# The product of turned probabilities and values in f16 halves, three passes in place of f32

**Profiler page.** The page is one execution under the profiler, slowest core; times in us unless marked ns, Lnnn a source line. Parts: engine busy times, 40 slices in busy tenths (PEclk is TensorE's granted clock), DMA queues, the critical chain, the costliest instruction groups (busy, mean ns, idle before and its releaser), DMA issues.

```text
span 368.7 us, 7021 instructions; the slowest of 8 cores (363.3 to 368.7 us)
## 1 busy us (share of the span) xinstructions
PE 324.6 (88%) x2206; PEld 259.5 (70%) x2206; DVE 258.6 (70%) x879; ACT 237.4 (64%) x616; POOL 214.7 (58%) x263
## 2 busy tenths in 40 slices
PE   8419937886999998989999999989999999999975
PEld 8307723554889786857788877868877887888863
DVE  3583166589698979896787765878697779765341
ACT  1413136396697778776977667948785868856450
POOL 2475469789788778885365634874764645423030
PEclk9765586699899999999999999999999999999999
DMA  6993008203200200041003000000000000000000
GB/s 188 322 317 115 0 0 292 110 0 108 66 0 2 60 0 2 1 130 44 2 0 116 0 3 0 3 0 3 2 2 0 2 2 2 2 14 3 14 13 17
DMA packets 5716, 18.02 MB, mean 49 GB/s; under 512 B 528, under 2 KB 2704, under 8 KB 5168
## 3 DMA queue, kind: packets, MB, share of 16 engines
q1 hardware_dynamic: 5680, 17.57, 14.6%
HBM read 17.05 MB, written 0.52 MB: 48 GB/s over the span
## 4 chain that ended last, share of the span: by engine, by line
PE 62%; DVE 19%; ACT 9%; issue 5%; DMA 3%; POOL 1%; SPq 0%; DVEq 0%; ACTq 0%; POOLq 0%
PE proj L1043 17%; PE context L1122 12%; PE proj L1221 8%; PE score L1043 6%; PE turn L1107 6%; PE proj L1211 4%; DVE prob L835 3%; DMA wst<-wqkv 3%; PE proj L1077 2%; DVE wof L875 2%; PE turn L1154 2%; DVE ss L780 2%; ACT pt L659 1%; DVE ctx_f L802 1%; DVE st L812 1%
## 5 line engine op out<-in xcount | busy, mean ns | idle before, releaser
L459 POOL TENSOR_SCALAR prob<-prob,rden 128x256 f32<-128x256 f32 x64 | 31.3, 489 | 99.9 <-DVE rden L845 92.4
L659 ACT ACTIVATE pt<-turn 128x512 f32<-128x512 f32 x64 | 38.0, 593 | 49.9 <-PE turn L1107 49.9
L434 POOL TENSOR_TENSOR rot<-y,tabc 128x512 f32<-128x512 f32 x36 | 46.2, 1284 | 17.5 <-DVE y L775 15.4
L835 DVE SCALAR_TENSOR_TENSOR prob<-marked,es 128x160 f32<-128x160 f32 (+3 forms) x64 | 49.3, 770 | 0.0
L1122 PEld LDWEIGHTS context<-pt,cvf 128*128 128x128 f32 x256 | 36.5, 193 | 15.4 <-ACT pt L659 8.3
L1122 PE MATMUL context<-pt,cvf 128*128 128x128 f32 x256 | 40.6, 281 | 7.4 <-ACT pt L659 4.1
L1043 PE MATMUL proj<-wch,xnh 128*128 128x512 f16 x112 | 45.7, 408 | 0.6 <-DVE y L775 0.5
L1043 PE MATMUL proj<-wcl,xnh 128*128 128x512 f16 x112 | 45.5, 406 | 0.0
L1043 PE MATMUL proj<-wch,xnl 128*128 128x512 f16 x112 | 45.3, 404 | 0.0
L1122 PE MATMUL context<-pt,vf 128*128 128x128 f32 x256 | 39.1, 275 | 0.0
L1107 PE MATMUL turn<-cs,prob 128*128 128x128 f32 x256 | 38.4, 273 | 0.0
(11 more groups left out here) (145 smaller groups left out, 835.4 us busy)
## 6 DMA issues: line engine op xcount, KB each, us to landing
wst<-wqkv SPq DMA_DIRECT2D x12, 512.0 KB, 6.9
qkb_in<-qkb SPq DMA_DIRECT2D x4, 512.0 KB, 8.3
wof<-wo SPq DMA_DIRECT2D x1, 2048.0 KB, 12.4
stage<-w1t SPq DMA_DIRECT2D x1, 1024.0 KB, 15.2
stage<-w3t SPq DMA_DIRECT2D x1, 1024.0 KB, 19.7
stage<-w2t SPq DMA_DIRECT2D x1, 1024.0 KB, 6.4
sml<-small SPq DMA_DIRECT2D x1, 840.5 KB, 12.3
wof<-x SPq DMA_DIRECT2D x1, 512.0 KB, 4.3
```

The lines of the kernel that those rows point to most:

```text
L434: pool.tensor_tensor(to, of, over_heads(tabc[:, tab, :]), ALU.mult).then_inc(rot_parts, 1)
L459: pool.tensor_scalar(prob[:, h, C:W], prob[:, h, C:W], rden[:, h, 1:2], 1.0, ALU.mult, ALU.mult).then_inc(p_ready, 1)
L659: act.activation(pt[:, i, :], T[i][:, :], ACT.Copy).then_inc(pt_ready, 1)
L835: dve.scalar_tensor_tensor(prob[:, h, 0:ns], marked[:, i, 0:ns], 0.5 * PICKED, es[:, i, 0:ns], ALU.is_ge, ALU.mult, accum_out=den[:, i, 0: ...
```

**Starting point.**

| | before |
|---|---|
| median of 3 runs, us | 368.48 (368.0 to 370.12) |
| profiled execution, us | 370.46, span of its slowest core 368.7 |
| spans of the 8 cores, us | 363.3 to 368.7 |
| granted TensorE clock, mean of a core | 0.935 to 0.953 |
| TensorE busy | 324.6 us (88%), 2206 matmuls |
| VectorE busy | 258.6 us (70%), 879 instructions |
| ScalarE busy | 237.4 us (64%), 616 instructions |
| GpSimd busy | 214.7 us (58%), 263 instructions |
| chain of work that ended last | TensorE 62%, VectorE 19%, ScalarE 9% |

**Reference program.**

```
xn = layernorm(x)                                   # x: (4, 1024, 256)
q  = rope(rmsnorm(xn @ Wq + bq))                    # 16 heads of 128
entries = softmax-weighted sums of 4 rows each      # 256 compressed rows
ck, cv = rope(rmsnorm(entries @ Wk + bk)), entries @ Wv + bv
sc = mask(q . ck / sqrt(128));  pw = softmax over the 8 largest scores
ctx_sparse = sum pw * cv[picked]
lk, lv = rope(rmsnorm(xn @ Wlk + blk)), xn @ Wlv + blv
pl = softmax(mask(q . lk / sqrt(128)))              # window: own 128 rows and the 128 before
ctx_local = pl @ lv
s = (ctx_sparse + ctx_local) * 0.5 @ Wo + bo
g = silu(fwht(silu(xn @ W1.T) * (xn @ W3.T)) @ W2.T)
out = x + s * g
```

**Patch.** The values, the compressed values and the turned probabilities are kept as two f16 tiles each, a high and a low half, instead of one f32 tile. ScalarE's evictions write the high halves (`vh`, `pth`). VectorE subtracts the high half from the PSUM bank into the low half (`values_low`, in the order of the step's jobs; `turned_low`, last in the step), and it is VectorE's instruction that now signals `v_done` and `pt_ready`. The compressed values get two more VectorE instructions, once. The product becomes twelve f16 matmuls (high x high, high x low, low x high for each of four tiles) in place of four in f32.

```diff
--- before.py
+++ after.py
@@ -182,7 +182,7 @@
 
         qh, ql = sb("qh", [P, 2, HG, P], F16), sb("ql", [P, 2, HG, P], F16)
         kh, kl = sb("kh", [P, HG, KVR], F16), sb("kl", [P, HG, KVR], F16)
-        vf = sb("vf", [P, KT, HG, D], F32)
+        vh, vl = sb("vh", [P, KT, HG, D], F16), sb("vl", [P, KT, HG, D], F16)
         YB, SB, FB, RB = 3, 2, 4, 4
         y = sb("y", [P, YB, HG, D], F32)
         sq = sb("sq", [P, SB, HG, D], F32)
@@ -221,7 +221,7 @@
         c_y, c_sq, c_t1, c_t2 = (scrap(n).rearrange(by_tile, e=ET) for n in ("y", "sq", "t1", "t2"))
         c_s, c_r = scrap("s"), scrap("r")
         ckh, ckl = sb("ckh", [P, C], F16), sb("ckl", [P, C], F16)
-        cvf = sb("cvf", [P, C // P, D], F32)
+        cvh, cvl = sb("cvh", [P, ET, D], F16), sb("cvl", [P, ET, D], F16)
 
 
         sloc = sb("sloc", [P, 2, 2 * P], F32)
@@ -229,9 +229,10 @@
         es = sb("es", [P, 2, C], F32)
         st = sb("st", [P, 2, 10], F32)
         nm = sb("nm", [P, 2, 2], F32)
+        c_v = marked[:, 0, :].rearrange("p (e d) -> p e d", e=ET)
         den, rden = sb("den", [P, 2, 2], F32), sb("rden", [P, 4, 2], F32)
         prob = sb("prob", [P, 4, W], F32)
-        pt = sb("pt", [P, 2, W], F32)
+        pth, ptl = sb("pth", [P, 2, W], F16), sb("ptl", [P, 2, W], F16)
 
 
         hid = sb("hid", [P, FC, HW], F32)
@@ -293,6 +294,7 @@
         fac_log, fac_done, q_negated = sem("fac_log"), sem("fac_done"), sem("q_negated")
         rot_parts, rotated, k_scaled = sem("rot_parts"), sem("rotated"), sem("k_scaled")
         hi_done, lo_done, v_done = sem("hi_done"), sem("lo_done"), sem("v_done")
+        v_hi, cv_hi, cv_done, pt_hi = sem("v_hi"), sem("cv_hi"), sem("cv_done"), sem("pt_hi")
 
         scores_done, scores_used, top8_done, locmax_done, max_done, exp_done = (
             sem("scores_done"), sem("scores_used"), sem("top8_done"), sem("locmax_done"), sem("max_done"),
@@ -563,8 +565,8 @@
                 if g:
 
                     act.wait_ge(pv_done, keys_before(g, j))
-                act.activation(vf[:, j, :, :].rearrange("p h d -> p (h d)"), bank_of(VAL, n)[:, :],
-                               ACT.Copy).then_inc(v_done, 1)
+                act.activation(vh[:, j, :, :].rearrange("p h d -> p (h d)"), bank_of(VAL, n)[:, :],
+                               ACT.Copy).then_inc(v_hi, 1)
 
             def factors(n):
                 kind, g, t, _ = CHAIN[n]
@@ -656,7 +658,7 @@
                 if m >= 2:
 
                     act.wait_ge(pv_done, m - 1)
-                act.activation(pt[:, i, :], T[i][:, :], ACT.Copy).then_inc(pt_ready, 1)
+                act.activation(pth[:, i, :], T[i][:, :], ACT.Copy).then_inc(pt_hi, 1)
 
             def staged_high(n):
                 h, _, src = staged_parts(n)
@@ -790,6 +792,19 @@
                 dve.tensor_tensor(l, bank_of(TURN, n)[:, :].rearrange("p (h d) -> p h d", h=HG), h,
                                   ALU.subtract).then_inc(lo_done, 1)
 
+            def values_low(n):
+                g, j = divmod(n, KT)
+                dve.wait_ge(v_hi, n + 1)
+                dve.tensor_tensor(vl[:, j, :, :].rearrange("p h d -> p (h d)"), bank_of(VAL, n)[:, :],
+                                  vh[:, j, :, :].rearrange("p h d -> p (h d)"), ALU.subtract).then_inc(v_done, 1)
+
+            def turned_low(m):
+                i = m % 2
+                cols = W
+                dve.wait_ge(pt_hi, m + 1)
+                dve.tensor_tensor(ptl[:, i, 0:cols], T[i][:, 0:cols], pth[:, i, 0:cols],
+                                  ALU.subtract).then_inc(pt_ready, 1)
+
             def context(q):
 
                 dve.wait_ge(pv_done, (q + 1) * HG)
@@ -914,8 +929,12 @@
                 dve.wait_ge(ckv_done, 1)
                 rows = SC[0][:, :].rearrange("p (e d) -> p e d", e=ET)
                 dve.tensor_tensor(c_y[:, :, :], rows[:, :, 0:D], over_heads(par("bk"), ET), ALU.add).then_inc(ck_step, 1)
-                dve.tensor_tensor(cvf[:, :, :], rows[:, :, D:2 * D], over_heads(par("bv"), ET),
+                dve.tensor_tensor(c_v[:, :, :], rows[:, :, D:2 * D], over_heads(par("bv"), ET),
                                   ALU.add).then_inc(ck_step, 1)
+                dve.wait_ge(ck_step, 2)
+                dve.tensor_copy(cvh[:, :, :], c_v[:, :, :]).then_inc(cv_hi, 1)
+                dve.wait_ge(cv_hi, 1)
+                dve.tensor_tensor(cvl[:, :, :], c_v[:, :, :], cvh[:, :, :], ALU.subtract).then_inc(cv_done, 1)
 
             def rotate_entries():
                 dve.wait_ge(ck_sq, 1)
@@ -1014,6 +1033,8 @@
                         add_bias(n)
                     elif kind == TURN:
                         low(n)
+                    elif kind == VAL:
+                        values_low(n)
                     elif kind in (FFU, DOWN):
                         {FFU: hidden, DOWN: gating}[kind](n)
                     elif kind == WOUT:
@@ -1033,6 +1054,8 @@
                     sum_squares(n)
                 if (q := CONTEXT_AFTER.get(m - LAG_PV)) is not None:
                     context(q)
+                if 0 <= m - LAG_TURN < TILES:
+                    turned_low(m - LAG_TURN)
 
         @block.tensor
         def _(pe):
@@ -1116,11 +1139,14 @@
                 if q and h == 0:
 
                     pe.wait_ge(ctx_done, q)
-                jobs = (cvf[:, 0, :], cvf[:, 1, :], vf[:, t, h, :], vf[:, t + 1, h, :])
+                if m == 0:
+                    pe.wait_ge(cv_done, 1)
+                jobs = [(cvh[:, n, :], cvl[:, n, :]) for n in range(ET)]
+                jobs += [(vh[:, j, h, :], vl[:, j, h, :]) for j in (t, t + 1)]
                 for n, v in enumerate(jobs):
                     cols = slice(n * P, n * P + P)
-                    ins = pe.matmul(X[:, h * P:h * P + P], v, pt[:, i, cols], start=(n == 0),
-                                    stop=(n == len(jobs) - 1))
+                    ins = split_product(X[:, h * P:h * P + P], v, (pth[:, i, cols], ptl[:, i, cols]), n == 0,
+                                        n == len(jobs) - 1)
                 ins.then_inc(pv_done, 1)
 
             def turn_rows(n):
```

**After the run.** Slower: a run takes 2.4% more time than it did.

The changed kernel takes 378.15 us (median of 4 runs, 376.13 to 379.21), the kernel before 368.68 us on the same chip. The ratio is 1.0245, with a 95% interval of 1.0188 to 1.0302: slower by about 9 us, 1.9 to 3.0%. All eight cores are slower: their spans go from 363.3–368.7 us to 369.0–377.4 us.

The account below looks back on a forecast made before the run. TensorE was taken to bound the kernel where the change acts, VectorE close behind. The sum 368.5 + 9 + 2 + 2 + 0.5 gave 382 us, set to 379 because VectorE's idle time may absorb more; range 366 to 391.

Parts of the forecast that it names:

- TensorE's gain: Product of probabilities and values: twelve f16 passes take 0.66 us against 0.89, giving back 0.23 us a head, 15 us of TensorE time.
- VectorE's added load: Subtractions from PSUM for every head and value tile add 58 us to VectorE; the stretch from 80 to 160 us grows about 9 us.
- VectorE's waits for the logistic chain: From 160 to 340 us, VectorE's 14.8 us of waits for ScalarE's logistic chain don't shrink.
- Two equally loaded engines: From 160 to 340 us, VectorE at 172 us and TensorE at about 171 wait for each other; 2 us added to 180.
- The drain: At the end, the low half enters the loop of turn, eviction and product; four to five heads and the last add 2 us.
- The split of the compressed values: Before the loop, the small split into halves adds perhaps 0.5 us.
- The opposite case: From 80 us on, VectorE's work slides into its waits and TensorE's 15 us mostly show: about 361 us; faster overall given 0.17.

**Why the prediction was right, and which of its steps were not.**

The prediction gave 379 us and slower; the kernel took 378.15 us against 368.68. The direction was right. That the number is so near is luck: the sum was 382 us, 3 us were taken off it without a term of their own, one term was put far too high, one too low, and TensorE's clock stood in none.

**The main cause of the loss is VectorE's subtraction of the turned probabilities, which stands last in VectorE's step and has no slack before its product.** Without it, the kernel took 0.9768 of the time before instead of 1.0245. TensorE waited for it ahead of 22 of its 64 products, 22.1 us on the slowest core, and in the changed kernel TensorE also ran at a lower clock in places, which carries 4.4 of the 8.2 us by which the cores are later in the mean. With all the work kept and the product and the output product one step later, the kernel took 0.995 of the time before instead of 1.0245; with only the output product later it took 1.015, so the slack for the product is worth 2.0%, 7.4 us. With the subtraction done but not waited for by its product, which read the high half twice, the ratio was 1.0024, 8.1 us less than the changed kernel. The kernel before was not run with these two shifts, so what slack would give without the change is not shown. TensorE's idle time ahead of the products, the mean of the cores, was 15.7 us before, 30.9 us in the changed kernel, and 15.1 us with both products later.

**TensorE's gain: right.** Twelve f16 passes of 0.055 us, 0.66 us in place of 0.89 us, were forecast from score products of 160 columns. The trace shows 0.67 us, with a weight load for each pass:

```profile
206.60 0.22 PE L1066 MATMUL context<-pth,cvh 128*128 128x128 f16 x1
206.66 0.22 PE L1066 MATMUL context<-ptl,cvh 128*128 128x128 f16 x1
206.71 0.22 PE L1066 MATMUL context<-pth,cvl 128*128 128x128 f16 x1
...
207.27 0.61 PE L1130 MATMUL turn<-cs,prob 128*128 128x128 f32 x4
```

The starts of the matmuls carry this, not their lengths of 0.22 us. The Trainium skill, "TensorE: Matmul & The Clock Gate", section "Back-to-back issue gap", gives 128/2.4 + 2.5 = 56 ns for an isolated gap and about 81 ns for a sustained stream of weight loads and matmuls. This trace has 56 ns in a stream with a weight load each, so the measurement decides against the 81 ns. By these 81 ns, as an estimate, twelve passes would take 0.97 us and gain nothing.

**Where the gain went: a part is in the time, and more was lost elsewhere.** When four more passes a head gave the 14 us back to TensorE, the time rose by only 5 us (1.0245 to 1.0382). But that run lost 1.2 us to a lower clock and the changed kernel 4.4 us. In stretches at full clock from head 16 on (of the 64 pairs of head and row tile, counted from 0), the four passes cost 6.9 of their 10.6 us. From head 20 to head 32 the changed kernel was even faster than the one before, 54.2 against 56.1 us.

**VectorE's added load: the term that was far too high.** The prediction added 84 × 0.687 = 58 us to VectorE's busy time, took it as full from 80 to 160 us (+9 us, with about 15 heads where the window holds 18 evictions) and nearly so from 160 to 340 us (+2 us). VectorE's busy time grew by 32.5 us, from 258.6 to 291.1, and from 80 to 160 us it reached 74.3 of 80, not 85. By the starts of the evictions, the changed kernel lost 1.3 us from head 0 to head 16 (155 us), not 9, and from head 20 to head 48 it gained 0.3 us (1.2 us at full clock) where 2 us of loss were added. VectorE's waits for the logistic chain, 14.8 us before, were said not to shrink; they shrank to 7.2 us. The added time was overstated for two reasons.

First, VectorE's instructions overlap: back to back, subtractions start 0.60 us apart though each is listed as 0.68 us, so 84 of them take about 50 us of the queue.

```profile
189.04 0.68 DVE L792 TENSOR_TENSOR ql<-proj,qh 128x512 f16<-128x512 f32 x1
189.64 0.67 DVE L798 TENSOR_TENSOR vl<-proj,vh 128x512 f16<-128x512 f32 x1
190.24 0.41 DVE L984 TENSOR_TENSOR sums<-proj,sums 128x256 f32<-128x256 f32 x1
```

Second, the selection, an older instruction that the change does not touch, became 15.6 us shorter in all, 49.3 to 33.7 us. Where no GpSimd instruction ran beside it, it took 0.37 us in both kernels; where one did, 0.91 us before and 0.62 us after, in the mean of the slowest core. The new subtraction ahead of it shifted it to where it met GpSimd less: 24 selections of 64 without overlap in place of 17, and with the subtraction left out it took 48.2 us again. One that did meet it:

```profile
186.20 1.27 POOL L436 TENSOR_TENSOR rot<-y,tabc 128x512 f32<-128x512 f32 x1
186.38 1.33 DVE L850 SCALAR_TENSOR_TENSOR prob<-marked,es 128x224 f32<-128x224 f32 x1
```

It starts at 186.38 and ends at 187.71, shortly after GpSimd's at 187.47, while others of its size take 0.4 us. The Trainium skill, "SBUF — State Buffer", section "Who interferes with whom", says that a VectorE instruction with two SBUF inputs contends with a GpSimd instruction that reads SBUF, and that the order of issue decides which of the two blocks. This trace agrees: all selections longer than 0.6 us on the slowest core, 33 before and 10 after, began while a GpSimd instruction was running. So part of VectorE's busy time before was waiting, and new work in the queue took its place.

**Two equally loaded engines: right in sign, wrong in cause.** The prediction said that two engines so equally loaded would need more than the present 180 us from 160 to 340 us. It took TensorE as busy for all of them, where the window lists 173.2 us before and 166.7 us after. The load alone was not enough: with 299.3 us busy on VectorE, more than in the changed kernel, the kernel with both products later ran at 0.995. But the load is not free either: with the product not waiting, the subtraction still cost 2.6%, 9.4 us, against the kernel without it, since the step's other waits on VectorE grew (idle time ahead of the projections' matmuls 20.0 against 17.1 us, and ahead of the products 21.6 against 17.9 us).

**The drain: the mechanism was right, its size too small.** It was put at 2 us, from four to five heads whose loop of turn, eviction and product gets longer. The period of the late heads went from 2.28 to 2.70 us as the subtraction entered their loop, near the 0.46 us and a hand-over that were forecast for one head, but more heads were in that loop, and from head 48 to the end of the span the kernel fell back by 5.3 us (2.9 to 8.2). About 3 us of it are the loop, and 2.3 us are TensorE's clock.

**TensorE's clock: a term that the sum did not have.** After head 16, the lower clock cost 4.4 us in the mean of the cores, found by comparing cores that do the same work: heads 32 to 48 took 75.2 us on four cores with a mean clock of 0.98 there, and 73.5 us on four at 1.00. On the slowest core the last output product ran with a granted clock of 0.50, the 1.2 GHz level, and took 3.75 us; before, it took 1.97 us:

```profile
363.67 1.97 PE L1221 MATMUL proj<-wof,ctx_f 128*128 128x256 f32 x8 [0.88 <-DVE ctx_f L802]
...
370.62 3.75 PE L1247 MATMUL proj<-wof,ctx_f 128*128 128x256 f32 x8 [0.88 <-DVE ctx_f L817]
...
370.50:374.50 4.00, 3.75 (x8) 2.52 (x8) 0.10 (x1) 0.00 (x0) 0.00 (x0) 0.50 0.00 0
```

TensorE had run with idle gaps ahead of that: 25.6 of 37 us busy from 340 us on. Five of the eight cores ended this way, with a last part (from the start of the last output product) of 6.8 us, and the other three with 5.0 us, as all cores before. That is 1.8 us on these five. In the whole kernel the mean clock went from 0.935 (slowest core before) to 0.916. Filler matmuls ahead of the late products did not hold the clock to the end. The lower clock costs less where the product does not wait: it cost 2.3 us with the subtraction not waited for, and 2.2 us with both products later. With four more passes a head no core was below 1.00 between heads 16 and 63, though 21 products waited on the slowest core. So what makes the clock fall in one stretch and not in another is not shown.

**The split of the compressed values:** it was put at 0.5 us. The changed kernel was 0.5 us behind at head 0; no run told the split apart.

**The opposite case, 361 us, needed VectorE's work to slide into its waits.** It did slide in: VectorE's wait for the scores, 16.9 us before, was gone. But the product then waited for the end of VectorE's step. Only with one step more for the product and the output product did part of the gain come out, 0.995.

**What to carry to other kernels.**

When work is added to an engine in a fixed pipeline of steps, ask first who waits for the end of that engine's step, and how many steps lie between; here one step more was worth 2.0%, nearly as much as the subtraction's work with nobody waiting for it, 2.6%. If a lag is changed, change those of all consumers behind it too: the product alone one step later gave 1.021, with the output product as well 0.995. An engine's busy time cannot be summed from listed lengths: take start-to-start times, and see which instructions are long only because another engine is in the way. Where cores do the same work, compare them stretch by stretch with their granted clocks: that tells what the clock costs, here about half of the loss, without another run.

**What the runs showed that was not expected.**

- An f16 matmul of 128×128 by 128 columns with its own weight load starts every 0.056 us at a granted clock of 1.00, in streams of twelve and of sixteen.
- The selection from SBUF takes 0.37 us alone and up to 2.14 us (before) beside a GpSimd instruction; 64 of them cost 49.3 us before and 33.7 us after, with no change to them.
- The mean granted clock was lower in the changed kernel (medians of the dies 0.944 and 0.937 before, 0.934 and 0.919 after), and this cost 4.4 us in the mean of the cores after head 16. The last output product took 3.75 us at 0.50 in place of 1.97 us. With only the output product one step later, the products waited as before (20.3 us on the slowest core), but the last output product ran at full clock on all eight cores.
